# Other orders of the units of a sequence pipeline on four engines, and another PSUM bank for delta's transposes

### What does this kernel compute?

```python
x = x + ln(ssm(ln(x)))        # per sequence
x = x + ln(moe(ln(x)))        # over all 8192 tokens
# ssm: xn = layernorm(x, w, b); x_in, z = split(xn @ in_w.T)
#      u = silu(causal_conv4(x_in) + b); delta_s, B, C = split(u @ x_proj.T)
#      delta = softplus(delta_s @ dt_w.T + dt_b)
#      h_t = h_{t-1} * exp(-delta_t) + B_t u_t;  y_t = C_t . h_t
#      return (y * silu(z)) @ out_proj.T + x
# moe: top 2 of 16 experts, weights renormalised;
#      each expert: ln((silu(x @ W1) * (x @ W3)) @ W2) * gamma + beta
```

### What was edited?

The lists of POOL, ACT, DVE and PE have another order, and many units take another sequence's turn: `carry(.., 1)`, `gate_z(.., 0)`, `conv_out(.., 0)` and `r_half(.., 2)` stand one entry earlier of their sequence, `scan`, `attend` and the statistics behind it one later, at the other end of the list. The turn of delta goes to `pA[:, 1]`, the second bank of the convolution, in place of `pR[:, 0]`, with the semaphores that this needs. `diagonal` and `odd` wait until y of the sequence before has used their buffers. One store of x1 moves behind two loads.

```diff
@@ -448,5 +448,5 @@
             store_x1(13)
-            store_x1(14)
             load_xr(15)
             load_early()
+            store_x1(14)
             load_late()
@@ -606,20 +606,20 @@
             def unit(q):
-                send(q[6], 0)
-                send(q[6], 1)
-                send(q[6], 2)
-                carry(q[3], 1)
                 join(q[3], 1)
-                send(q[6], 3)
+                rstd_4(q[5])
                 carry(q[3], 2)
                 join(q[3], 2)
-                address(q[5])
-                carry(q[3], 4)
                 join(q[3], 4)
+                send(q[6], 0)
                 join(q[3], 8)
+                carry(q[3], 4)
+                send(q[6], 1)
+                send(q[6], 2)
                 carry(q[3], 8)
-                rstd_1(q[0])
+                send(q[6], 3)
+                token(q[4])
                 rstd_3(q[4])
+                rstd_1(q[0])
+                address(q[5])
                 residual(q[4])
-                token(q[4])
-                rstd_4(q[4])
+                carry(q[2], 1)
             run_units(NS, NS + DEPTH, unit)
@@ -743,3 +743,3 @@
                 for f in range(2):
-                    i = eng.activation(dec1[:, s % 2, f, :], pR[:, 0, :], ACT.Tanh, scale=ndtw[:, f:f + 1], bias=ndtb[:, f:f + 1])
+                    i = eng.activation(dec1[:, s % 2, f, :], pA[:, 1, :], ACT.Tanh, scale=ndtw[:, f:f + 1], bias=ndtb[:, f:f + 1])
                 i.then_inc(dec1_ready, 1)
@@ -887,35 +887,35 @@
             def unit(q):
-                r_half(q[4], 2)
-                conv_out(q[3], 0)
-                gate_z(q[3], 0)
-                rt_copy(q[4], 2)
+                xb_norm(q[2])
                 r_half(q[4], 4)
+                block_decay(q[4], 0)
+                rt_copy(q[4], 2)
+                conv_out(q[3], 1)
+                block_decay(q[4], 1)
                 gate_z(q[3], 1)
-                gram_copy(q[4])
-                r_half(q[4], 8)
                 rt_copy(q[4], 4)
+                r_half(q[4], 8)
+                xs_copy(q[3])
+                weights(q[6])
+                xn_full(q[2])
                 rt_copy(q[4], 8)
-                yh_copy(q[4], 2)
+                decay(q[3])
+                gram_copy(q[4])
                 rt16_copy(q[4], 0)
+                yh_copy(q[4], 2)
                 rt16_copy(q[4], 1)
-                yh_copy(q[4], 8)
-                block_decay(q[4], 0)
                 yh_copy(q[4], 4)
-                block_decay(q[4], 1)
+                yh_copy(q[4], 8)
                 x1_norm(q[5])
+                decay_from_tanh(q[3])
+                r_odd(q[3])
                 ht_copy(q[4], 0)
-                weights(q[6])
+                gate_z(q[2], 0)
                 ht_copy(q[4], 1)
-                xn_full(q[2])
+                r_half(q[3], 2)
                 y_first(q[4])
-                xb_norm(q[1])
-                conv_out(q[3], 1)
                 xf_norm(q[5])
-                xs_copy(q[3])
                 xf_twice(q[5])
-                r_odd(q[3])
-                decay(q[3])
-                xft_copy(q[5])
-                decay_from_tanh(q[3])
                 bct_copy(q[3], 0)
+                conv_out(q[2], 0)
+                xft_copy(q[5])
                 bct_copy(q[3], 1)
@@ -1062,2 +1062,3 @@
                     return
+                need(eng, y_step, s, 11, 10, ago=1)
                 need(eng, diag_t, s, 1, 1)
@@ -1068,2 +1069,3 @@
                     return
+                need(eng, y_step, s, 11, 8, ago=1)
                 need(eng, odd_t, s, 1, 1)
@@ -1259,10 +1261,22 @@
             def unit(q):
+                attend(q[5])
+                stats_3(q[5])
+                aggr_3(q[5])
+                var_3(q[5])
+                shift_3(q[5])
+                dots(q[3])
+                scan(q[4], 0)
+                scan(q[4], 1)
                 stats_4(q[5])
+                shift_1(q[1])
                 aggr_4(q[5])
-                stats_1(q[0])
                 var_4(q[5])
+                expand(q[3], 0)
+                stats_1(q[0])
+                aggr_1(q[0])
+                shift_4(q[5])
                 fold(q[4], 8)
                 gather(q[4], 8)
+                expand(q[3], 1)
                 fold(q[4], 4)
-                shift_4(q[5])
                 gather(q[4], 4)
@@ -1271,29 +1285,17 @@
                 fold(q[4], 1)
-                expand(q[3], 0)
-                gather(q[4], 1)
-                expand(q[3], 1)
-                decayed(q[4])
-                dots(q[3])
-                with_diagonal(q[4])
                 logits(q[5])
+                gather(q[4], 1)
                 largest(q[5])
-                margin(q[5])
+                odd(q[3])
                 where(q[5])
+                decayed(q[4])
                 choose(q[5])
+                with_diagonal(q[4])
+                margin(q[5])
                 gated(q[4])
                 positions(q[5])
-                mask(q[3], 4)
                 diagonal(q[3])
-                odd(q[3])
-                mask(q[3], 2)
-                attend(q[4])
-                stats_3(q[4])
-                aggr_3(q[4])
-                aggr_1(q[0])
-                var_3(q[4])
                 var_1(q[0])
-                shift_3(q[4])
-                shift_1(q[0])
-                scan(q[3], 0)
-                scan(q[3], 1)
+                mask(q[3], 4)
+                mask(q[3], 2)
             run_units(NS, NS + DEPTH, unit)
@@ -1455,3 +1457,3 @@
                 if f == 0:
-                    need(eng, u_ready, s, 2, 2, ago=1)
+                    need(eng, dec1_ready, s, 2, 1, ago=1)
                 else:
@@ -1477,5 +1479,5 @@
                 need(eng, xs_ready, s, 1, 1)
-                need(eng, ht_ready, s, 2, 1, ago=1)
+                need(eng, u_ready, s, 2, 2)
                 for t in range(NT4):
-                    i = eng.transpose(pR[:, 0, tile(t)], xs[:, s % 2, t, 0:1].broadcast_to([P, P]), ident[:, :])
+                    i = eng.transpose(pA[:, 1, tile(t)], xs[:, s % 2, t, 0:1].broadcast_to([P, P]), ident[:, :])
                 i.then_inc(ds_t, 1)
@@ -1535,3 +1537,3 @@
                 if h == 2:
-                    need(eng, dec1_ready, s, 2, 1)
+                    need(eng, ht_ready, s, 2, 1, ago=1)
                 elif h == 4:
@@ -1635,26 +1637,34 @@
             def unit(q):
+                conv(q[3], 1, 0)
+                xf_turn(q[6])
                 bc_turn(q[4], 1)
-                diag_turn(q[4])
-                project_gate(q[3], 0)
+                conv(q[3], 1, 1)
+                route(q[6])
                 odd_turn(q[4])
-                gram(q[4], 4)
+                conv(q[3], 1, 2)
+                diag_turn(q[4])
+                conv(q[3], 1, 3)
                 gram(q[4], 2)
-                rank(q[6])
-                r_turn(q[4], 2)
                 project_gate(q[3], 1)
-                project_out(q[5])
-                gram(q[4], 8)
                 r_turn(q[4], 4)
-                level(q[4], 2)
+                project_state(q[3])
+                rank(q[6])
+                x_turn(q[2])
                 r_turn(q[4], 8)
-                level(q[4], 4)
+                delta_turn(q[3])
+                gram(q[4], 4)
+                project_out(q[5])
+                gram(q[4], 8)
                 r16_turn(q[4], 0)
+                level(q[4], 2)
                 r16_turn(q[4], 1)
+                level(q[4], 4)
                 level(q[4], 8)
-                conv(q[3], 1, 0)
+                next_b(q[3])
+                conv(q[2], 0, 0)
                 states(q[4], 0)
                 states(q[4], 1)
-                x_turn(q[2])
+                project_gate(q[2], 0)
                 h_turn(q[4], 0)
-                conv(q[3], 1, 1)
+                conv(q[2], 0, 1)
                 h_turn(q[4], 1)
@@ -1662,14 +1672,6 @@
                 from_state(q[4], 1)
-                for k in range(2, 4):
-                    conv(q[3], 1, k)
-                conv(q[2], 0, 0)
-                project_state(q[3])
-                conv(q[2], 0, 1)
-                delta_turn(q[3])
                 conv(q[2], 0, 2)
                 bc_turn(q[3], 0)
-                xf_turn(q[5])
-                next_b(q[3])
                 conv(q[2], 0, 3)
-                route(q[5])
+                r_turn(q[3], 2)
             run_units(NS, NS + DEPTH, unit)
```

More of the change, by code:

```diff
@@ L606, in unit @@
             def unit(q):
+                join(q[3], 1)
+                rstd_4(q[5])
+                carry(q[3], 2)
+                join(q[3], 2)
+                join(q[3], 4)
                 send(q[6], 0)
+                join(q[3], 8)
+                carry(q[3], 4)
                 send(q[6], 1)
                 send(q[6], 2)
-                carry(q[3], 1)
-                join(q[3], 1)
+                carry(q[3], 8)
                 send(q[6], 3)
-                carry(q[3], 2)
-                join(q[3], 2)
```

(122 more changed lines are left out.)

### What does the profiler show before the change?

The page is one execution under the profiler, slowest core; times in us unless marked ns, Lnnn a source line. Parts: engine busy times, 40 slices in busy tenths (PEclk is TensorE's granted clock), DMA queues, the critical chain, the costliest instruction groups (busy, mean ns, idle before and its releaser), DMA issues.

```text
span 1038.6 us, 25911 instructions
## 1 busy us (share of the span) xinstructions
PE 918.0 (88%) x6851; PEld 786.2 (76%) x6851; DVE 728.3 (70%) x2459; ACT 721.8 (69%) x1422; POOL 636.1 (61%) x820
## 2 busy tenths in 40 slices
PE   5999999999999999998842599999999999999955
PEld 2777777766777777777731599999999999999922
DVE  2379777889777888777773276776776777777746
ACT  3677787777877777766622477777777777787626
POOL 2344766677666777666646166666666666666647
PEclk9999999999999999999875699999999999999978
DMA  4001222021111011111066431111111111111075
GB/s 127 11 11 32 92 88 73 30 88 52 46 50 32 30 52 42 37 35 33 23 243 267 139 126 47 46 51 50 49 47 52 45 47 50 47 47 52 21 280 206
DMA packets 54157, 75.20 MB, mean 72 GB/s; under 512 B 11104, under 2 KB 32866, under 8 KB 53377
## 3 DMA queue, kind: packets, MB, share of 16 engines
q1 hardware_dynamic: 42784, 54.87, 16.8%
q0 software_dynamic: 8672, 16.93, 4.5%
q10 hardware_dynamic: 2560, 1.75, 0.5%
HBM read 47.09 MB, written 27.41 MB: 72 GB/s over the span
## 4 chain that ended last, share of the span: by engine, by line
PE 56%; DVE 21%; issue 11%; POOL 6%; ACT 2%; DMA 2%; SPq 1%; POOLq 0%; another core or an unknown queue 0%; DVEq 0%; ACTq 0%
PE pA L1701 11%; PE pR L1701 10%; PE pB L1709 5%; PE pY L1709 5%; PE pY L1559 4%; DVE y_both L1122 4%; PE pA L1445 3%; PE pY L1578 3%; PE pY L1595 3%; DVE placed L1253 2%; POOL chosen_scratch L646 2%; DVE y_both L1110 2%; PE pR L1587 2%; DVE y_both L1141 2%; DVE y_both L1134 2%
## 5 line engine op out<-in xcount | busy, mean ns | idle before, releaser
L646 POOL DMA_INDIRECT chosen_scratch<-yo,got_id x143 | 147.9, 1034 | 94.0 <-issue 88.2
L955 ACT ACTIVATE stage<-w_sb 128x1024 f32 x143 | 151.2, 1057 | 56.9 <-issue 56.9
L603 POOL DMA_INDIRECT slots_scratch<-xrow,send_at x128 | 139.4, 1089 | 37.6 <-issue 35.5
L1337 DVE TENSOR_TENSOR hidT<-pR,sil 128x512 f32<-128x512 f32 x143 | 98.9, 692 | 88.3 <-ACT sil L950 60.6
L1701 PE MATMUL pA<-xsT,stage 128*128 128x128 f32 x1144 | 153.0, 277 | 0.4 <-ACT xsT L939 0.4
L1701 PE MATMUL pR<-xsT,stage 128*128 128x128 f32 x1144 | 152.0, 276 | 0.0
L1701 PEld LDWEIGHTS pA<-xsT,stage 128*128 128x128 f32 x1144 | 140.9, 194 | 0.7 <-ACT xsT L939 0.7
L1701 PEld LDWEIGHTS pR<-xsT,stage 128*128 128x128 f32 x1144 | 140.0, 193 | 0.0
L1445 PE MATMUL pA<-xn,taps 128*128 128x512 f32 x256 | 128.2, 604 | 1.0 <-DVE taps L989 1.0
L636 POOL TENSOR_TENSOR ers<-eve,neg_half 128x1 f32<-128x1 f32 x143 | 81.5, 570 | 56.0 <-DVE eve L1349 41.8
L950 ACT ACTIVATE sil<-pA 128x512 f32<-128x512 f32 x143 | 85.2, 596 | 28.6 <-PE pA L1701 24.3
(11 more groups left out here) (191 smaller groups left out, 2101.7 us busy)
## 6 DMA issues: line engine op xcount, KB each, us to landing
got<-slots_scratch SPq DMA_DIRECT2D x143, 65.0 KB, 1.9
w_sb<-chosen_scratch SPq DMA_DIRECT2D x16, 512.0 KB, 5.3
w_sb<-in_w_dram SPq DMA_DIRECT2D x1, 6144.0 KB
xin<-in_x_dram SPq DMA_DIRECT2D x16, 256.0 KB
xr<-in_x_dram SPq DMA_DIRECT2D x16, 256.0 KB
x_scratch<-x SPq DMA_DIRECT2D x16, 256.0 KB
w_sb<-in_w_dram SPq DMA_DIRECT2D x4, 1024.0 KB
fx<-x_scratch SPq DMA_DIRECT2D x1, 4096.0 KB
```

What stands on the lines that cost most here:

```text
L603: eng.indirect_dma_start(slots_d, bass.IndirectOffsetOnAxis(ap=send_at[:, s % 2, k, t:t + 1], axis=0), xrow[:, s % 2, k, t, :], None).then ...
L646: eng.indirect_dma_start(chosen_d, bass.IndirectOffsetOnAxis(ap=got_id[:, j % NGOT:j % NGOT + 1], axis=0), yo[:, q, :], None, bounds_check ...
L955: eng.activation(stage[:, j % NSTAGE, :, :].rearrange("p k f -> p (k f)"), w13_sb[:, bass.ds(e, 1), :, :].rearrange("p o k f -> p (o k f)" ...
L1337: eng.tensor_tensor(hidT[:, p, :], pR[:, p, :], sil[:, p, :], ALU.mult).then_inc(hid_ready, 1)
```

### How fast was the old version?

| | |
|---|---|
| time, median of 3 | 1038.88 us (1036.8 to 1041.35) |
| the profiled execution: time, span | 1040.41 us, 1038.6 us |
| PE busy | 918.0 us (88%) |
| DVE busy | 728.3 us (70%) |
| ACT busy | 721.8 us (69%) |
| POOL busy | 636.1 us (61%) |

### What was expected?

The prediction took a circle of waits through DVE and PE to bound stage 1, with PE's 29.3 us as floor. A gain of 1.25 us a round over 16 rounds, 20 us, gave 1019 us, 80% range 1000 to 1042.

### What happened to the run time?

The edit saved 3.2% of the run time.

The kernel after took 1006.31 us (median, 1005.3 to 1006.73), the one before 1039.05 us (1036.8 to 1041.35): the ratio is 0.9683, with a 95% interval of 0.9661 to 0.9706. That is 32.7 us less.

A forecast was written before the change was run, and what follows sets the result against it.

The forecast's parts named there:

- a circle of DVE and PE: Stage 1: a circle of waits through DVE's work and PE's grams and states sets the 31.65 us round, not PE alone.
- PE's part behind the diagonal: Stage 1, PE: two turns of Rh, 0.54 us each, leave this part, making it some 1 us shorter.
- DVE's stretch from the fold to the diagonal: Stage 1, DVE: one expand (0.71 us) and the dots leave, odd (0.68 us) enters; some 0.5 to 1 us less.
- The leg through residual, carry and rstd_4: Stage 1, POOL and ACT: carry from u (2.16 us) precedes rstd_4; leg about as long as PE's, may give part back.
- PE's 29.3 us a round as the floor: Stage 1: PE's busy time per round is the least a round can take, 2.35 us below the present round.
- The strongest counter-case: Stage 1: residual, carry, rstd_4 and first fold outlast PE's chain, 1 us a round, 1055 us; slower overall had chance 0.16.

### Why was the prediction right in direction and too small?

**The main cause.** Stage 1 finishes one sequence in each round, of 31.65 us before and 29.05 us after. Before, the round was set by a circle: VectorE (DVE) folds y and works on to the diagonal product, TensorE (PE) then makes the last gram, the levels and the states, and the copy of the first part of y into y_both lets the next fold start. The product `placed` (two SBUF inputs, on VectorE) stood in this circle at the time of a carry on GpSimd (POOL), and took 2.06 us in place of 0.28 us. The new order put the two at different times. With this collision alone taken away from the kernel before, by one input of that product moved to PSUM, the kernel took 1019.7 us: 19.0 of the 32.7 us. The kernel after is faster than that by another 13.4 us. The shares don't simply add up: in the kernel after the circle has room, and with 3.5 us of work added to it a round became only 2.3 us longer at full clock. By this the 1.8 us of the collision would cost the kernel after some 0.6 us a round, 9 us in all (an estimate from that run).

The forecast, 20 us less, didn't name this collision; so far as the time fell by it, the forecast's direction was luck.

**That a circle of DVE and PE set the round, not PE alone:** right. The kernel before waited 1.7 us a round on PE for the diagonal product; the kernel after has no such wait among PE's, and in 14 of 16 rounds the fold no longer waits for the copy of y.

**PE's part behind the diagonal, forecast 1 us shorter:** right. From the start of the last gram to the copy into y_both it was 12.9 us before (321.64 to 334.54) and 11.9 us after (331.93 to 343.80). But this is not what the next fold waits for in the kernel after: the copy of the round before ends at 315.33, and the fold starts at 316.64, behind DVE's own statistics.

**DVE's stretch from the fold to the diagonal, forecast 0.5 to 1 us shorter:** this is the step that was mis-sized. It fell from 18.0 to 14.3 us, by 3.7 us. The forecast counted operations that enter or leave (an expand, the dots, `odd`), and took each at its duration before. But durations were part of what changed: `placed` lost 1.78 us, and `gap` (0.66 to 0.16 us) and a cast (0.38 to 0.16 us) lost 0.7 us more, each of which had ended with an operation of POOL. These 2.5 us are two thirds of the 3.7. The 1.2 us that are left are near what the forecast gave to the operations; it left out that a mask (0.41 us) leaves the stretch as well.

The 2.06 us stood in the trace of before, and it is seven times the 0.28 us that the same product took in one of the first rounds (at 97.9 us), when POOL's carry started only after it had ended (98.84 us). The Trainium skill names the cause to look for, in "SBUF — State Buffer", section "Who interferes with whom": a VectorE instruction with two SBUF inputs contends with a GpSimd instruction that reads SBUF, and one with at most one SBUF input, outside the two-port modes, does not. By that rule the product with one input in PSUM should not be held, and the trace agrees: 0.28 us.

**The leg through residual, carry and rstd_4, forecast to give a part back:** a part was given back, but in another way. From the diagonal's end to the next fold it took 1.1 us more (13.7 to 14.8 us). It wasn't a wait for rstd_4: that was done at 315.43. The small product behind it, shift_4, took 0.94 us in place of 0.15 us and ended at 316.72, beside a carry of POOL that ended at 316.69.

**PE's 29.3 us a round as the floor:** wrong. The round became 29.05 us, and PE's busy time in it 28.1 us (193.38 of 200 us) with the same instructions. The same matmuls can fill more or less of PE's time: the last gram added 0.68 us right behind its wait before (321.64 to 322.32), and 0.45 us in the kernel after, where it follows the output projection without a gap (332.09 to 332.54). It isn't the length of the waits: with one input of `placed` in PSUM, PE waited 1.0 us a round in place of 2.5 us, and was busy for 29.2 us all the same. Busy time measured in one order was no floor for another. The Trainium skill, "Perfetto Trace Analysis", section "Identifying the Most-Contended Engine", says that for TensorE the busy share of the matmuls is no good measure of the room that is left, and names the weight loads' share as one of two better ones. The weight loads were 71% (142.15 of 200 us) before and 76% (151.42 us) after: 22.5 and 22.0 us a round, well under both rounds.

**Delta's bank,** which the forecast gave no term: alone it does nothing (1039.4 us), but the new order without it takes 1027.2 us, 20.9 us more than with it. There PE waits 1.0 us a round for a copy between two turns in one bank: rounds at full clock take 29.9 us in place of 29.05 us. In six of the 15 rounds PE's granted clock falls as well (to a mean of 0.95), and they take 31.5 to 31.8 us; that is about half of the 20.9 us. The two parts of the change are worth more together than apart.

**The strongest counter-case,** that residual, carry, rstd_4 and the first fold would become one chain longer than PE's and the round 1 us longer, did not come. The order of POOL's list is that sensitive, though: in the kernel before with `place` in PSUM, one send moved behind the carries cost 24 us.

What stays open: how the 13.4 us that the collision doesn't explain divide between the carry that starts earlier, the operations that left DVE's stretch, PE's own order, and the bank. In the kernel before without the collision the chain ran through ACT's decay and POOL's carries, so that an earlier carry may be a part; no run isolates it. What the traces do show is where the time went on PE: from that kernel to the kernel after, a round fell from 30.2 to 29.05 us, PE's waits in it only from 1.0 to 0.9 us, and its busy time from 29.2 to 28.2 us for the same 201 matmuls. The store of x1 that moved was not tried alone.

### What carries over to other kernels?

Before you cost a re-ordering by adding and removing operations, look for operations in the critical stretch that take several times what their size explains, and lay the other engines' timelines beside them: a re-ordering changes durations too. Where a VectorE product with two SBUF inputs meets GpSimd's elementwise work, try one input in PSUM: here it took the product out of the collision without a change of order (19 us of 1039 by one tile's place). And don't take an engine's busy time under one order for the floor under another (here 29.3 us, and the round came out at 29.05 us).

### What was not expected of the hardware?

- A VectorE product of 128x128 with two SBUF inputs took 2.06 us where it takes 0.28 us elsewhere, until 0.16 us after a GpSimd product had ended; it had started 0.59 us before that product's recorded start (spans on POOL are rough). Products of a few columns were stretched as well: `gap` to 0.66 us in place of 0.16 us.
- One SBUF input alone was no safe sign: `ve` (128x4, one input) took 1.37 us in the kernel after and ended 0.04 us after a carry. With `placed` computed seven times the carry met that product instead, and `ve` took 0.23 us.
- It seems to go both ways: GpSimd's carry from u took 2.16 us beside a long VectorE product with two SBUF inputs in the kernel before, and 1.52 us in the kernel after.
- A GpSimd indirect send did not hold such a product: `placed` took 0.28 us in the kernel after while a send ran beside it.
